# Expert-weight halves, routing of two batches and the turn of their weights in a Mamba and mixture-of-experts kernel: another order

## The edit

In each pair ScalarE makes the high half of `w2` right after the scan, that of `w3` once the last gated product is made and that of `w1` once the last projection is done, in place of `w1` and `w3` behind the first norm and `w2` behind the second; GpSimd makes the low halves in the order `w2`, `w3`, `w1` and then those of the tokens. Batch 0's logits run before unit 0 and batch 1's before unit 1. VectorE routes batch 0, makes its shares, and routes batch 1, all before unit 0's product; batch 1's shares come ahead of unit 6, with the exponential for them behind unit 4 on ScalarE, between two table loads. TensorE turns batch 0's weights before unit 2, and batch 1's before unit 10, into the banks of that unit; the split of batch 1's weights moves from units 8 to 16 to units 16 to 24. TensorE waits for four of the five low halves before unit 0, in place of three.

```diff
@@ gpsimd
+                weights_low("w2", 2)
+                weights_low("w3", 1)
                 weights_low("w1", 0)
-                weights_low("w3", 1)
                 for x_ in pair:
                     pool.wait_ge(act_done, at(act_of, p, f"xhi{x_}"))
                     lower(xlo[x_][:, :], h[x_][:, :], xhi[x_][:, :]).then_inc(parts_made, 1)
-                weights_low("w2", 2)
@@ scalar
-                for x_ in pair:
-                    squares(x_, h[x_][:, :], f"h{NL - 1}")
+                weights_high("w2", 2)
+                squares(0, h[0][:, :], f"h{NL - 1}")
+                act.wait_ge(dve_done, at(dve_of, p, f"gated{NC - 1}{NL - 1}1"))
+                weights_high("w3", 1)
+                act.wait_ge(pe_done, at(pe_of, p, f"out{NL - 1}1"))
+                weights_high("w1", 0)
+                squares(1, h[1][:, :], f"h{NL - 1}")
                 for x_ in pair:
                     rstd_of(x_, "msf", "lnf")
-                weights_high("w1", 0)
-                weights_high("w3", 1)
...
-                weights_high("w2", 2)
-                for x_ in pair:
+                def second_share(x_):
                     act.wait_ge(dve_done, at(dve_of, p, f"dm{x_}"))
                     act.activation(ex2[x_][:, :], dm[x_][:, :], ACT.Exp).then_inc(act_done, 1)
+                second_share(0)
                 act.preload_act_table_set(SILU)
...
                 for i in range(MOE):
+                    if i == 10:
+                        for c in range(NC):
+                            act.wait_ge(pe_done, at(pe_of, p, "combT1" if c else "turned1"))
+                            act.activation(combT[1][:, c * BANK:(c + 1) * BANK], ps[0:E, 2 * c, :], ACT.Copy).then_inc(act_done, 1)
                     act.wait_ge(gate_made, p * MOE + i + 1)
                     act.activation(sg[:, i % 2, :], ps[:, i % 2, :], ACT.Silu).then_inc(silu_made, 1)
                     if i == 1:
-                        for x_ in pair:
-                            act.wait_ge(pe_done, at(pe_of, p, f"combT{x_}"))
-                            act.activation(combT[x_], banks(4 + 2 * x_, 2)[0:E, :], ACT.Copy).then_inc(act_done, 1)
+                        act.wait_ge(pe_done, at(pe_of, p, "combT0"))
+                        act.activation(combT[0], banks(4, 2)[0:E, :], ACT.Copy).then_inc(act_done, 1)
+                    if i == 4:
+                        act.preload_act_table_set(LOGEXP)
+                        second_share(1)
+                        act.preload_act_table_set(SILU)
@@ tensor
-                for x_ in pair:
-                    pe.wait_ge(dve_done, at(dve_of, p, "x21"))
+                def logits(x_, bank):
+                    pe.wait_ge(dve_done, at(dve_of, p, f"x2{x_}"))
                     for t in range(TB):
-                        ins = nc.tensor.matmul(ps[:, 4 + x_, t * E:(t + 1) * E], h[x_][:, t * P:(t + 1) * P], rwT[:, :], start=True, stop=True)
+                        ins = nc.tensor.matmul(ps[:, bank, t * E:(t + 1) * E], h[x_][:, t * P:(t + 1) * P], rwT[:, :], start=True, stop=True)
                     ins.then_inc(pe_done, 1)
-                def turn_weights():
-                    for x_ in pair:
-                        pe.wait_ge(dve_done, at(dve_of, p, f"comb{x_}"))
-                        for t in range(TB):
-                            ins = nc.tensor.transpose(ps[0:E, 4 + 2 * x_ + t // 4, (t % 4) * P:(t % 4 + 1) * P], comb[x_][:, t, :], ident[:, :])
-                        ins.then_inc(pe_done, 1)
-                    pe.wait_ge(act_done, at(act_of, p, "combT1"))
+                def turn_weights(x_, blocks, bank):
+                    for t in blocks:
+                        ins = nc.tensor.transpose(ps[0:E, bank + (t - blocks[0]) // 4, (t % 4) * P:(t % 4 + 1) * P], comb[x_][:, t, :], ident[:, :])
+                    ins.then_inc(pe_done, 1)
...
-                pe.wait_ge(parts_made, p * PARTS + 3)
+                pe.wait_ge(act_done, at(act_of, p, "lna1"))
+                logits(0, 6)
+                pe.wait_ge(parts_made, p * PARTS + 4)
                 for i in range(MOE):
                     x_, c, e, m = unit_of(i)
-                    if i == LAG:
+                    if i == NC * EX * HM:
                         pe.wait_ge(parts_made, (p + 1) * PARTS)
+                    if i == 1:
+                        logits(1, 7)
                     if i == 2:
-                        turn_weights()
+                        pe.wait_ge(dve_done, at(dve_of, p, "comb0"))
+                        turn_weights(0, range(TB), 4)
+                        pe.wait_ge(act_done, at(act_of, p, "combT0"))
                     if i >= 2:
                         pe.wait_ge(prod_made, p * MOE + i - 1)
+                    if i == 10:
+                        pe.wait_ge(dve_done, at(dve_of, p, "comb1"))
+                        turn_weights(1, range(TB // 2), 0)
+                        turn_weights(1, range(TB // 2, TB), 2)
+                        pe.wait_ge(act_done, at(act_of, p, "combT1"))
@@ vector
-                for x_ in pair:
+                def route(x_):
...
-                for x_ in pair:
+                def shares(x_):
...
-                SPLIT, LATER = 5, 8
+                SPLIT, LATER = 5, 16
+                route(0)
+                shares(0)
+                route(1)
                 for i in range(MOE):
...
+                    if i == 6:
+                        shares(1)
```

More of the change, by code:

```diff
@@ L90, in pe_layer @@
                 + of(0, f"back0{l}", f"back1{l}", f"out{l}") + of(1, f"back0{l}", f"back1{l}", f"out{l}"))
+    routed = ["lg", "max0", "eq0", "cand0", "first0", "pick0", "left", "max1", "eq1", "cand1", "first1", "pick1", "dm"]
+    shared_out = ["rsum", "wt0", "wt1", "share0", "share1", "comb"]
     act_of = order(*both("xT"), *sum((act_layer(l) for l in layers), []),
-                   *both("sqf"), *both("lnf", "rstdf"), "w1hi", "w3hi", *both("sqa"), *both("lna", "rstda"), *both("xhi"), "w2hi", *both("rexp"), *both("combT"),
+                   "w2hi", "sqf0", "w3hi", "w1hi", "sqf1", *both("lnf", "rstdf"), *both("sqa"), *both("lna", "rstda"), *both("xhi"),
+                   "rexp0", "combT0", "rexp1", "turned1", "combT1",
                    *both("sqb"), *both("lnb", "rstdb"), *both("o"))
@@ L96, in program @@
                    *both("normed", "x1"), *both("x2"),
-                   *both("lg", "max0", "eq0", "cand0", "first0", "pick0", "left", "max1", "eq1", "cand1", "first1", "pick1", "dm"),
-                   *both("rsum", "wt0", "wt1", "share0", "share1", "comb"),
-                   *both("whi", "wrest", "wmid", "wlo", "wparts"),
+                   *of(0, *routed), *of(0, *shared_out), *of(1, *routed), "whi0", "wrest0", "wmid0", "wlo0", "wparts0", *of(1, *shared_out),
+                   *of(1, "whi", "wrest", "wmid", "wlo", "wparts"),
                    *both(*[f"y{c}" for c in range(NC)]), *both("x4"))
     pe_of = order(*both("xT"), *sum((pe_layer(l) for l in layers), []),
-                  *both("msf"), *both("centred"), *both("var"), *both("logits"), *both("combT"), *both("centred2"), *both("var2"), *both("oT"))
+                  *both("msf"), *both("centred"), *both("var"), *both("logits"), "combT0", "turned1", "combT1", *both("centred2"), *both("var2"), *both("oT"))
     UNITS = NC * N
@@ L1167, in per_token @@
                     return v[:, :].unsqueeze(2).broadcast_to([P, TB, E])
-                for x_ in pair:
+                def route(x_):
                     dve.wait_ge(experts_loaded, 16 * (len(loads) - LAYERS))
                     dve.wait_ge(pe_done, at(pe_of, p, f"logits{x_}"))
-                    nc.vector.tensor_tensor(lg[x_][:, :, :], ps[:, 4 + x_, 0:TB * E].rearrange("p (t e) -> p t e", e=E),
+                    nc.vector.tensor_tensor(lg[x_][:, :, :], ps[:, 6 + x_, 0:TB * E].rearrange("p (t e) -> p t e", e=E),
                                             ebias[:, :].unsqueeze(1).broadcast_to([P, TB, E]), ALU.add).then_inc(dve_done, 1)
```

## The computation

```python
# x: 4 batches x 1024 tokens x 128 features
h = x
for i in range(2):                                   # two Mamba layers
    h = h + mamba_block(rmsnorm(h, norm_w[i]), ...)  # projections, conv, selective scan, gate, out-projection
x = layernorm(x + rmsnorm(h, norm_f_w))
# feed-forward: 8 experts, the best 2 for each token, and one shared expert
sg, su = x @ sw1, x @ sw3
shared_out = (silu(sg) * su) @ sw2
logits = x @ router_w.T + experts_bias
rw, sel = top_k(logits, 2);  rw = softmax(rw)
cw = (one_hot(sel, 8) * rw[..., None]).sum(axis=1)
g, u = einsum('td,edh->teh', x, w1), einsum('td,edh->teh', x, w3)
moe_out = einsum('te,teh,ehd->td', cw, silu(g) * u, w2)
out = layernorm(x + moe_out + shared_out)
```

## The kernel as it stood

| | |
|---|---|
| time, median of 3 runs | 1438.01 us (1435.28 to 1440.72) |
| profiled execution: its time, its span | 1441.83 us, 1439.8 us |
| busy: PE, VectorE, ScalarE, GpSimd | 81%, 77%, 68%, 62% |
| chain that ended last: VectorE, PE, issue, ScalarE, GpSimd | 38%, 35%, 15%, 8%, 3% |
| in it: scan L1120, expert products L934 | 28%, 19% |
| expert stage of the first pair starts (first L934) | 543.99 us |

### Its profile

One profiled execution on the slowest core, in us unless ns is written; L12 is line 12 of the kernel. 1 busy time (PEld: TensorE's weight loads), 2 busy tenths in 40 slices (PEclk: granted clock), 3 DMA queues, 4 the chain that ended last, 5 costly groups with the idle time before them and its releaser, 6 DMA issues.

```text
span 1439.8 us, 18666 instructions
## 1 busy us (share of the span) xinstructions
PE 1163.7 (81%) x6720; PEld 892.2 (62%) x6720; DVE 1110.2 (77%) x1351; ACT 982.7 (68%) x1548; POOL 890.5 (62%) x446
## 2 busy tenths in 40 slices
PE   4958787876878777999986787878578887689997
PEld 3447677435767635777633677763367776467774
DVE  3579999658999948756555899986499998586563
ACT  3668898376899753555466899955679994555555
POOL 1049999224999945565502699980279996555653
PEclk8969999987999997999997899999799999899999
DMA  6103333011333310000001133320123331000000
GB/s 160 33 23 102 104 104 103 8 33 38 105 104 105 91 30 1 1 1 1 1 29 33 59 103 105 104 72 0 33 75 106 105 104 52 1 0 1 1 1 29
DMA packets 52013, 77.74 MB, mean 54 GB/s; under 512 B 6257, under 2 KB 18514, under 8 KB 51922
## 3 DMA queue, kind: packets, MB, share of 16 engines
q1 hardware_dynamic: 51922, 76.56, 17.5%
HBM read 73.92 MB, written 2.62 MB: 53 GB/s over the span
## 4 chain that ended last, share of the span: by engine, by line
DVE 38%; PE 35%; issue 15%; ACT 8%; POOL 3%; SPq 0%; DMA 0%; DVEq 0%; POOLq 0%; ACTq 0%
DVE hs L1120 28%; PE ps L934 19%; POOL hs L433 3%; PE ps L840 3%; DVE dBu L1105 3%; PE ps L877 2%; PE ps L732 2%; PE ps L855 2%; ACT dBu L468 1%; ACT dBu L470 1%; PE ps L864 1%; PE ps L706 1%; PE ps L926 1%; DVE eq L1178 1%; ACT sp L533 1%
## 5 line engine op out<-in xcount | busy, mean ns | idle before, releaser
L433 POOL TENSOR_TENSOR hs<-hs,work 128x1024 f32<-128x1024 f32 x256 | 612.9, 2395 | 116.3 <-DVE hs L1120 92.4
L789 PE MATMUL ps<-ident,hs 128*128 128x128 f32 x2048 | 281.3, 281 | 127.0 <-POOL hs L433 127.0
L564 ACT ACTIVATE tok<-work,A_s 128x1024 f32<-128x1024 f32 x256 | 292.5, 1143 | 84.0 <-DVE hs L1120 70.9
L789 PEld LDWEIGHTS ps<-ident,hs 128*128 128x128 f32 x2048 | 222.0, 142 | 185.1 <-POOL hs L433 170.7
L546 ACT ACTIVATE dBu<-sp,BT 128x256 f32<-128x256 f32 x768 | 330.4, 494 | 0.0
L1120 DVE TENSOR_TENSOR_SCAN hs<-tok,hs,ps 128x512 f32<-128x512 f32 x256 | 312.7, 1262 | 3.9 <-PE ps L750 3.0
L1120 DVE TENSOR_TENSOR_SCAN hs<-tok,ps 128x512 f32<-128x512 f32 x256 | 297.3, 1202 | 10.8 <-issue 10.6
L750 PE MATMUL ps<-ident,dBu 128*128 128x128 f32 x2048 | 273.7, 279 | 18.0 <-ACT dBu L546 9.2
L438 POOL TENSOR_TENSOR glo<-dBu,ghi 128x512 fp32r<-128x512 f32 x144 | 188.3, 1308 | 144.7 <-ACT ghi L641 144.4
L750 PEld LDWEIGHTS ps<-ident,dBu 128*128 128x128 f32 x2048 | 239.7, 145 | 20.9 <-ACT dBu L546 10.8
L934 PE MATMUL ps<-xhi,w_parts 128*128 128x512 f32 x576 | 193.8, 418 | 2.9 <-ACT dBu L649 2.2
(11 more groups left out here) (154 smaller groups left out, 1323.9 us busy)
## 6 DMA issues: line engine op xcount, KB each, us to landing
work<-C_rows SPq DMA_DIRECT2D x256, 256.0 KB, 3.1
tok<-in_L_attn_x SPq DMA_DIRECT2D x4, 512.0 KB, 5.6
w_s<-in_L_ffn_w SPq DMA_DIRECT2D x2, 1024.0 KB, 9.2
out<-tok SPq DMA_DIRECT2D x4, 512.0 KB, 3.2
dBu<-in_L_attn_in_proj_w SPq DMA_DIRECT2D x1, 512.0 KB
C_rows<-hs SPq DMA_DIRECT2D x8, 64.0 KB, 1.9
w_s<-in_L_ffn_sw SPq DMA_DIRECT2D x3, 128.0 KB, 4.3
dBu<-in_L_attn_out_proj_w SPq DMA_DIRECT2D x1, 256.0 KB
```

The lines of the kernel that those rows point to most:

```text
L433: nc.gpsimd.tensor_tensor(slot(hC, k), slot(hs, k), Cn[:, k % DEEP, :].unsqueeze(1).broadcast_to([P, HF, BANK]), ALU.mult).then_inc(hC_rea ...
L564: act.activation(dA[:, (j % 2) * HF + f, :], delta[x_][:, f, :], ACT.Exp, scale=A_s[:, l, f, n:n + 1]).then_inc(dA_ready, 1)
L789: ins = nc.tensor.matmul(y_block(c, b, f), slot(hC, k)[:, f, b * P:(b + 1) * P], ident[:, :], is_transpose=True, start=n == 0 and b % 2 == ...
```

## Expected

TensorE alone was taken to bound the streaming experts. Per pair -4.4 + 2.6 + 1.0 + 0.5 = -0.3 us, two pairs -0.6, taken as -2: 1436 us, between 1429 and 1443.

## Timing with the edit

New time over old: 1.0059, so slower.

The change made the kernel slower: 1446.82 us, median of 6 runs (1445.11 to 1447.49), against 1437.78 us, median of 6 runs, before; the ratio is 1.0059, 95% interval 1.0046 to 1.0071, that is 6.6 to 10.2 us. The profiled execution took 1445.11 us, its span 1443.3 us.

What follows compares the result with a forecast made beforehand.

Steps and rivals of the forecast that it cites:

- The stream's price: Expert stream, where TensorE has no slack: batch 1's deferred work gives back 2.6 + 1.0 + 0.5 us per pair.
- The table loads and batch 1's shares: Expert stream: two table loads between units four and five, about 1 us reaching TensorE; batch 1's shares on VectorE, about 0.5 us.
- Batch 1's turn, with the wait for its copy: Expert stream at unit ten: half of 3.57 us, plus a wait under 1.10 us for the second copy, 2.6 us together.
- The head's gain: From the scan's end to the first spread of routing weights: that spread comes at 559.5 instead of 563.89, 4.4 us earlier.
- the waits themselves: Ahead of the experts: VectorE waits about 3 us for GpSimd at `h<-xT,h`; `eq` may wait 2 to 3 us for token halves.
- Batch 0's combined weights: Ahead of unit 2: `comb0`, which TensorE waits for and turns, comes 4 to 6 us earlier.
- the norm's wait: At the norm's addition `h<-xT,h`: VectorE waits about 3 us while GpSimd's third weight half still runs.
- The further 1.4 us: Whole kernel: -0.6 us taken as -2 us, since the likeliest rest was a norm waiting less for GpSimd.
- The other side: Both norm products wait for GpSimd, head gains 2 us, stream gives back 6: slower by 8 us, 1446; slower had 0.08.

## Afterwards

### Why the prediction was wrong

The prediction was 1436 us (1429 to 1443), with 72% for a time within 0.5% of before; the kernel took 1446.82 us against 1437.78 before, ratio 1.0059 (1.0046 to 1.0071).

**The main cause.** The last part of batch 1's routing (the exponential with two table loads, the shares, and the turn and copies of its weights) moved from the wait ahead of the experts into the expert stream, where TensorE has no slack: from the first spread of routing weights to the last down product the stream went from 151.5 to 155.8 us in each pair. With that work left out of the changed kernel it took 151.4 us again, and the kernel 1434.4 us. The head, from the end of a pair's scan to that first spread, gave only 2.1 us a pair against it, because the third of the low weight halves, which GpSimd now makes early, runs into the first norm: with `w1`'s halves alone put back behind that norm, the head gave 6.2 us a pair and the kernel took 1433.9 us. Sum over both pairs, from marks in the traces: head -4.2, stream +8.7, behind the stream +2.6, +7.1 us.

**The stream's price: forecast 4.1 us a pair, measured 4.3.** Right in the sum, not in its parts. (An expert unit is one half of one expert for 512 tokens of one batch; number 4 is the first that needs the routing.) The table loads and batch 1's shares were put at 1.5 us and cost 2.2 (units 4 to 7 took 11.18 us for 8.97). By the trace the loads cost little alone, 0.46 us of idle TensorE, but they make the product of unit 5 late, and the shares then stand in VectorE's queue ahead of unit 6's product, for which TensorE idled 1.29 us. The shares were put at 0.5 us; in that queue they took 2.6 us (566.56 to 569.18), where the same operations took 1.2 us before: two of them took 1.35 us for 0.36 while GpSimd made the low half of a product. No run moved loads or shares alone. Batch 1's turn, with the wait for its copy, was put at 2.6 us and cost 1.9 (units 8 and 9 with the turn took 6.20 us for 4.34). With the loads one unit earlier, where ScalarE waited for the first spread, and the shares two units earlier, units 4 to 7 took 1.9 us less in the first pair, and the kernel took 1440.3 us.

A load takes 1.28 us in these traces. The Trainium skill, page "ScalarE: Activation LUTs", section "What ACT_TABLE_LOAD costs", gives about 1283 ns for the load itself, the same for every set; the trace agrees.

**The head's gain: forecast 4.4 us a pair at the first spread, measured 2.2 and 2.0. This term failed.** The forecast had the waits themselves, in about their size: about 3 us for GpSimd at the first norm, where 3.3 were measured, and 2 to 3 us for the token halves in the comparison chain, where one step took 2.33 us instead of 0.22. It put the first on the addition `h<-xT,h`; the product ahead of it waited instead and took 4.55 us for 1.28, and the addition 1.23 us. The forecast left out what follows from that wait. TensorE idled 5.96 us until product and addition were done, where it had idled 2.69 before, its granted clock fell to 1.2 GHz (0.55 over the next 6 us), and the centring took 6.15 us, where it takes 4.43 at full clock. Putting `w1`'s halves back behind that norm gave 4.1 and 4.2 us at the first spread: that is the net price of the wait with what follows from it, where 3 us were forecast for it. Batch 0's combined weights were thus turned only 3.3 us earlier than before, where 4 to 6 were forecast. The forecast also left out VectorE's order: batch 1's routing, 3.1 us, now stands between batch 0's shares and the products and split that follow. By the trace that split started 2.0 us after its input was copied, where it had started at once before, so of the 4.3 us that unit 2 came earlier, 2.1 were gone at the first spread; no run moved this routing alone. With the weight halves moved alone in the kernel before, and the routing left as it was, the head gained 0.3 us: nearly all of the 6 us that the comparison had waited was paid back ahead of it.

The Trainium skill, page "SBUF — State Buffer", section "SBUF: two separate sides", says that a VectorE instruction with two SBUF inputs and a GpSimd instruction that reads SBUF exclude each other for the length of the one that began first. The trace agrees: the norm's product, which reads two SBUF operands, waited until GpSimd's last weight half ended at 524.02 us and was done 1.08 us later.

**Behind the stream: nothing was forecast, +1.75 and +0.88 us were measured.** This was missing from the sum. In the first pair the transposes of the output fell into a stretch at half clock; the timeline of the change shows two groups of eight alike, of which the second took nearly twice as long, and the window gives the clock over the second:

```profile
724.31 1.09 PE L731 MATMUL ps<-ident,h 128*128 128x128 f32 x8 [1.84 <-DVE h L1281]
726.41 1.97 PE L731 MATMUL ps<-ident,h 128*128 128x128 f32 x8 [1.00 <-DVE h L1281]
```
```profile
726.00:730.00 4.00, 3.59 (x20) 3.60 (x21) 0.35 (x1) 1.66 (x3) 0.00 (x0) 0.58 0.42 131
```

In the kernel before the second group took 1.10 us behind the same idle of 1.00 us, and the granted clock from 726 to 730 us was 1.00:

```profile
727.30 1.10 PE L718 MATMUL ps<-ident,h 128*128 128x128 f32 x8 [1.00 <-DVE h L1255]
```

With the 16 transposes that follow (2.50 us for 1.91) the stretch took 1.5 us longer in the change. Whether the change brings such stretches, or they fall so by its timing, is open: from the last down product to the next pair's first scan operation it took from 79.54 us (with batch 1's deferred work left out) to 82.61 us (the change) in the traces of the six kernels, 80.86 before. The second pair's 0.88 us is not explained.

**The step that failed,** then, is the head's term, twice too large: the norm's wait cost 4.1 us with the half clock behind it and not 3, and batch 1's routing ahead of the split, which only the trace shows, was not in it. The part behind the stream was left out as well. In sum it was -2.10 + 4.36 + 1.31 = +3.57 us a pair in place of -0.3. The further 1.4 us that were granted on the side of a gain, from -0.6 to -2 us, had no row behind them. The other side was named, 1446 us by a head that gains 2 us and a stream that gives back 6, but it stood outside the range, and slower was given 8%. That it comes so near 1446.82 us is in part luck: the head did gain only 2 us, but one operation of the norm waited and not two, and where it had 6 us given back in the stream, 4.4 were given back there and 1.3 behind it.

### What to carry to other kernels

Work taken out of a wait ahead of a saturated engine's stream is not free inside it: its price is read at the place where it lands, in each engine's queue, and a place one or two units earlier can take the same work for less, here 1.9 us less in one pair. When GpSimd's work is moved, look for every VectorE operation with two SBUF inputs in the new window; a wait removed there can come back as another one further up the same chain, as 6 us at the comparison came back at the norm and in the centring behind it. A wait in which TensorE idles is to be priced with the half clock that can follow it, here 1.7 us, and not by its own length alone.

### What the runs showed of the hardware that was not expected

Single stretches at half clock cost 1.7 us in the centring (6.15 for 4.43 us), 1.6 us over 18 expert products (5.99 for 4.40) with the halves moved alone, and 0.9 us over eight output transposes (1.97 for 1.10). The idle just ahead does not settle it: behind the same 1.00 us of idle the transposes ran at full clock in the kernel before.

With `w1` put back behind the norm, one and the same kernel took 1429.04 to 1439.50 us, and its time went broadly with the mean granted clock of the run: 0.957 in the shortest, 0.942 in the longest. What decides between them is not shown.
